# A decoder layer on one core: gate and up products in plain fp32, and batch 1's front work moved

## The diff under test

The gate and up products take the fp32 weights and activations as they are, one product for each half of the inner width in place of three passes; all splitting of weights and of x2 falls away. Batch 1's rank transposes move from the end of step 2 to step 1, into a bank of the shared order, and its ranks on VectorE from step 3 to step 1; its statistics move from step 5 to step 3, its x1 and q from steps 9 and 10 to 6 and 7, its q bands from 14 and 18 to 10 and 14. GpSimd computes batch 1's residual ahead of the first maxima. ScalarE spreads batch 1's router values before it copies v.

```diff
-SIDE = {0: (("k0", 1),), 1: (("k0", 2),), 2: (("k0", 3), ("q0", 1)), 3: (("k1", 0), ("q0", 2)),
-        4: (("k1", 1), ("k1", 2)), 5: (("k1", 3),), 8: (("q0", 3),), 9: (("x1T", 1),), 10: (("q1", 0),), 14: (("q1s", 0),),
-        18: (("q1s", 1),)}
+SIDE = {0: (("k0", 1),), 1: (("k0", 2), ("rank", 1)), 2: (("k0", 3), ("k1", 0)), 3: (("q0", 1), ("k1", 1)), 4: (("q0", 2), ("k1", 2)),
+        5: (("k1", 3),), 6: (("x1T", 1),), 7: (("q1", 0),), 8: (("q0", 3),), 10: (("q1s", 0),), 14: (("q1s", 1),)}
...
-        rank_bank = (e_bank[0], o_bank)
+        rank_bank = (e_bank[0], e_bank[(SLOT_OF[("rank", 1)] + 2) % E_BANKS])
...
-            def split_weights(i):
...
-                link(nc.gpsimd.tensor_copy(hi[:, e, :], w[:, e, :]))
-                nc.gpsimd.tensor_tensor(lo[:, e, :], w[:, e, :], hi[:, e, :].bitcast(F32), ALU.subtract).then_inc(w_lo, 1)
...
-            done = 0
             split_q(0)
+            residual_1()
             for g in range(B * SETS):
+                if g == 1:
+                    split_q(1)
                 max_parts(g)
                 if g == 0:
-                    residual_1()
                     power(1, TT).then_inc(rstd_ready, 1)
...
                 if g == 2:
-                    split_q(1)
...
-                for i in range(done, min(2 * FFNS, done + (0, 3, 3, 3, 3, 3, 3, 0)[g])):
-                    split_weights(i)
-                    done = i + 1
...
                 nc.scalar.copy(x2t[:, 1, :], e_bank[2][:, 0:T]).then_inc(x2t_ready, 1)
-                nc.scalar.copy(x2t_hi[:, 1, :], e_bank[2][:, 0:T]).then_inc(x2t_hi_ready, 1)
...
             k_band_of(0)
+            spread_weights(1)
             v_of(1)
...
-                if n == 0:
-                    spread_weights(1)
...
-            def split_x2t():
-
+            def copy_x2t():
                 src = chain_src("x2T", 0)
-                nc.vector.tensor_copy(x2t_hi[:, 0, :], src[:, 0:T]).then_inc(x2t_hi_ready, 1)
-                dve.wait_ge(x2t_hi_ready, 1)
-                nc.vector.tensor_tensor(x2t_lo[:, 0, :], src[:, 0:T], x2t_hi[:, 0, :].bitcast(F32),
-                                        ALU.subtract).then_inc(x2t_split, 1)
                 nc.vector.tensor_copy(x2t[:, 0, :], src[:, 0:T]).then_inc(x2t_ready, 1)
...
+                if n == 1:
+                    rank_rows(1)
                 if n == 3:
-                    rank_rows(1)
-                if n == 5:
                     dve.wait_ge(residual_ready, 1)
                     statistics_of(pre_ln, TT)
...
                 for c in range(IC):
-                    for k, (w, x) in enumerate(((hi, x2t_hi), (lo, x2t_hi), (hi, x2t_lo))):
-                        if k == 2:
-                            pe.wait_ge(x2t_split, b + 1)
-                        last = nc.tensor.matmul(dst[f % 2][:, T * c:T * c + T], w[:, e, P * c:P * c + P], x[:, b, :],
-                                                start=(k == 0), stop=(k == 2))
+                    last = nc.tensor.matmul(dst[f % 2][:, T * c:T * c + T], w[:, e, P * c:P * c + P], x2t[:, b, :],
+                                            start=True, stop=True)
                 last.then_inc(full, 1)
...
-                if n == 2:
-
-                    pe.wait_ge(v_ready, 2)
-                    spread_rows(1)
...
                     if n == FILLED[0]:
 
-                        pe.wait_ge(rank_done, 2)
+                        pe.wait_ge(v_ready, 2)
                     keep_busy(o_bank, 2)
```

More of the change, by code:

```diff
@@ L117, in decoder_layer @@
         wd_sb = sb("wd_sb", [P, FFNS, IC, D])
-        wg_hi, wg_lo, wu_hi, wu_lo = (sb(n, [P, FFNS, INNER], F32R) for n in ("wg_hi", "wg_lo", "wu_hi", "wu_lo"))
         ident = sb("ident", [P, P])
@@ L170, in decoder_layer @@
         x2t = sb("x2t", [P, B, T])
-        x2t_hi, x2t_lo = sb("x2t_hi", [P, B, T], F32R), sb("x2t_lo", [P, B, T], F32R)
         logits = sb("logits", [P, TT, EXPERTS])
@@ L229, in decoder_layer @@
         h_ready, ht_ready, attn_ready = sem("h_ready"), sem("ht_ready"), sem("attn_ready")
-        x2_ready, x2t_ready, x2t_hi_ready, x2t_split, logits_ready, e_neg_ready = (
-            sem(n) for n in ("x2_ready", "x2t_ready", "x2t_hi_ready", "x2t_split", "logits_ready", "e_neg_ready"))
-        w_lo = sem("w_lo")
+        x2_ready, x2t_ready, logits_ready, e_neg_ready = (sem(n) for n in ("x2_ready", "x2t_ready", "logits_ready", "e_neg_ready"))
         g_full, u_full, y_full = sem("g_full"), sem("u_full"), sem("y_full")
@@ L580, in _ @@
                     exps(unit_of(n))
-                if n == 0:
-                    spread_weights(1)
                 for item in SIDE.get(n, ()):
+                    if item[0] == "rank":
+                        continue
                     if item[0] == "x1T":
@@ L675, in rank_rows @@
                     dve.wait_ge(later_ready, 1)
-                dve.wait_ge(rw_rows, b + 1)
+                if b == 0:
+                    dve.wait_ge(rw_rows, 1)
+                else:
+                    dve.wait_ge(slot_full, SLOT_OF[("rank", 1)] + 1)
                 for t in range(TT):
@@ L888, in _ @@
             normalize(x2, pre_ln, 0, 1, x2_ready)
-            split_x2t()
+            copy_x2t()
             add_router_bias(0)
@@ L907, in _ @@
                     normalize(x2, pre_ln, TT, 2, x2_ready)
-                if n == CHAIN_AT[1][3]:
-                    x2_low()
                 if n == CHAIN_AT[1][4]:
@@ L967, in spread_rows @@
                     last = nc.tensor.transpose(rank_bank[b][:, P * t:P * t + P], rw_wide[:, TT * b + t, :], ident[:, :])
-                last.then_inc(rw_rows, 1)
+                return last
             def x1_transposed_into(dst, b):
@@ L985, in _ @@
             keep_busy(e_bank[2], 14)
-            spread_rows(0)
+            spread_rows(0).then_inc(rw_rows, 1)
             k_proj(0)
@@ L1045, in take_slot @@
                     else:
-                        freed, times = {"oT": (h_ready, 1), "hT": (ht_ready, 1), "attn": (attn_ready, 1),
+                        freed, times = {"rank": (rank_done, 2), "oT": (h_ready, 1), "hT": (ht_ready, 1), "attn": (attn_ready, 1),
                                         "x2T": (x2t_ready, 1), "router": (logits_ready, 1)}[kind]
@@ L1139, in router @@
                 pe.wait_ge(x2t_ready, b + 1)
-                if b == 1:
-                    pe.wait_ge(x2t_hi_ready, 2)
                 for t in range(TT):
@@ L1149, in up @@
                 b, e = divmod(f, FFNS)
[L1150 to L1155, removed]
+                w, name, dst, full, used = {"gate": (wg_sb, "wg", g_bank, g_full, silu_done),
+                                            "up": (wu_sb, "wu", u_bank, u_full, hidden_ready)}[part]
+                if f == 0:
+                    pe.wait_ge(ld[name], 16)
+                    if part == "gate":
+                        pe.wait_ge(maxima, STEPS_ATT)
+                pe.wait_ge(x2t_ready, b + 1)
                 if f >= 2:
@@ L1187, in side @@
                 dst = take_slot(item)
-                if kind in ("k0", "k1"):
+                if kind == "rank":
+                    last = spread_rows(1)
+                elif kind in ("k0", "k1"):
                     if n > 3:
```

## The program it belongs to

```python
# 1: a router ranks the rows; the upper half of the ranks take the mirrored row
output = output.at[barange, topk_index].set(x[barange, l - 1 - topk_index])
x = layernorm(x + output)
# 2: cross attention, 16 heads of width 8, over 512 context rows
x = layernorm(x + (softmax(q @ k.T / sqrt(8)) @ v) @ Wo + bo)
# 3: one shared and 8 routed experts of inner width 256, top 2 by sigmoid score
expert = lambda x, Wg, Wu, Wd: (silu(x @ Wg.T) * (x @ Wu.T)) @ Wd.T
out = expert(x, Wg_s, Wu_s, Wd_s)
for e in range(8):
    out = out + cw[..., e:e+1] * expert(x, Wg[e], Wu[e], Wd[e])
x = layernorm(x + out)
```

## Where the time went without the edit

| | |
|---|---|
| median of 3 runs | 121.64 us (121.59 to 122.12) |
| profiled execution: own time, span of the profile | 121.73 us, 120.0 us |
| TensorE busy | 112.8 us (94%) |
| VectorE busy | 92.0 us (77%) |
| ScalarE busy | 73.7 us (61%) |
| GpSimd busy | 51.4 us (43%) |
| chain that ended last: share of TensorE | 81% |
| of that, gate and up products (L1162) | 21% |
| of that, down products (L1179) | 11% |
| granted TensorE clock | 0.998 |

### One profiled run, no edit

How to read it: one execution, slowest core, us unless ns; L and a number is a source line. 1 busy time by engine, 2 the same in 40 slices (tenths; PEclk the granted TensorE clock), 3 DMA queues, 4 the chain that set the end, 5 groups by cost and what they waited for, 6 DMA issues and landing times.

```text
span 120.0 us, 2690 instructions
## 1 busy us (share of the span) xinstructions
PE 112.8 (94%) x982; PEld 86.4 (72%) x982; DVE 92.0 (77%) x194; ACT 73.7 (61%) x161; POOL 51.4 (43%) x105
## 2 busy tenths in 40 slices
PE   5998999899999999999999999999999999999920
PEld 5976756685455654655566577999999999999920
DVE  6599599987888888988852357975996799965672
ACT  0866685586988978988767573445465524645200
POOL 7952033489798938669302000222433204422211
PEclk9999999999999999999999999999999999999999
DMA  1847698000000000000000000000000000100001
GB/s 39 257 142 267 193 428 343 3 0 0 3 8 0 0 0 5 0 0 5 0 0 0 5 0 0 0 0 5 0 0 0 3 0 8 44 0 0 5 0 44
DMA packets 2877, 5.43 MB, mean 45 GB/s; under 512 B 432, under 2 KB 2224, under 8 KB 2480
## 3 DMA queue, kind: packets, MB, share of 16 engines
q1 hardware_dynamic: 2000, 4.40, 10.6%
q10 hardware_dynamic: 864, 0.85, 2.1%
HBM read 4.99 MB, written 0.26 MB: 44 GB/s over the span
## 4 chain that ended last, share of the span: by engine, by line
PE 81%; issue 5%; DVE 5%; DMA 4%; ACT 1%; POOLq 1%; POOL 1%; DVEq 0%
PE ring L1162 21%; PE o_bank L1086 15%; PE e_bank L1179 11%; PE ring L1028 9%; PE e_bank L1062 7%; DMA x_sb<-x_rows_dram 4%; PE e_bank L945 2%; PE e_bank L1071 2%; PE e_bank L928 2%; PE o_bank L928 1%; PE e_bank L946 1%; PE e_bank L950 1%; PE e_bank L1074 1%; PE e_bank L1123 1%; PE e_bank L982 1%
## 5 line engine op out<-in xcount | busy, mean ns | idle before, releaser
L876 DVE TENSOR_REDUCE neg_max<-ring 128x2 f32<-128x1024 f32 x32 | 38.2, 1222 | 6.0 <-PE ring L1028 5.8
L514 ACT ACTIVATE probs<-e_bank 128x512 f32<-128x512 f32 x64 | 34.3, 596 | 8.6 <-PE e_bank L1062 8.0
L407 POOL TENSOR_TENSOR x<-x,scaled 128x256 f32<-128x256 f32 x14 | 10.4, 744 | 30.7 <-ACT scaled L558 17.8
L1086 PE MATMUL o_bank<-probs,v_aug 128*32 128x256 f32 x256 | 20.2, 391 | 0.0
L1062 PE MATMUL e_bank<-q_max,k_band 32*128 32x256 f32 x128 | 18.8, 325 | 0.3 <-ACT q_max L505 0.3
L1179 PE MATMUL e_bank<-wd_sb,ctx_sb 128*128 128x128 f32 x140 | 18.3, 274 | 0.0
L1179 PEld LDWEIGHTS e_bank<-wd_sb,ctx_sb 128*128 128x128 f32 x140 | 17.0, 191 | 0.0
L1028 PE MATMUL ring<-k_band,q_band 32*128 32x512 f32 x64 | 16.0, 494 | 0.0
L818 DVE SCALAR_TENSOR_TENSOR silu<-tanh_sb,ring 128x512 f32<-128x512 f32 x18 | 12.3, 684 | 4.7 <-ACT tanh_sb L542 4.4
L826 DVE TENSOR_TENSOR ctx_sb<-ring,silu 128x512 f32<-128x512 f32 x18 | 12.4, 691 | 3.6 <-PE e_bank L1179 3.2
L558 ACT ACTIVATE scaled<-e_bank,weight 128x128 f32<-128x128 f32 x24 | 7.5, 366 | 11.8 <-PE e_bank L1179 11.8
(11 more groups left out here) (172 smaller groups left out, 203.6 us busy)
## 6 DMA issues: line engine op xcount, KB each, us to landing
wg_sb<-w_gate_dram SPq DMA_DIRECT2D x1, 1152.0 KB, 5.0
wu_sb<-w_up_dram SPq DMA_DIRECT2D x1, 1152.0 KB, 8.6
wd_sb<-w_down_dram SPq DMA_DIRECT2D x1, 1152.0 KB, 10.9
ctx_sb<-ctx_t_dram ACTq DMA_DIRECT2D x2, 256.0 KB, 5.5
flip_sb<-x_flip_dram SPq DMA_DIRECT2D x2, 128.0 KB, 5.1
x_sb<-x_rows_dram ACTq DMA_DIRECT2D x1, 128.0 KB, 4.3
x_sb<-x_rows_dram SPq DMA_DIRECT2D x1, 128.0 KB, 5.2
out_dram<-x SPq DMA_DIRECT2D x1, 128.0 KB, 1.8
```

Source lines behind the costliest of these rows:

```text
L407: nc.gpsimd.tensor_tensor(x2_b, x2_b, scaled[:, m % 2, :], ALU.add).then_inc(added, 1)
L514: nc.scalar.activation(probs[:, w % 3, 2 * jp + half, :, :], src[:, :].rearrange("p (c t) -> p c t", c=2), ACT.Exp, scale=SCALE).then_inc( ...
L876: nc.vector.tensor_reduce(neg_max[:, g, t, 2 * jp:2 * jp + 2], ring[n % 2][:, :, :], AX.X, ALU.max, negate=True).then_inc(maxima, 1)
L1086: last = nc.tensor.matmul(o_bank[32 * j:32 * j + 32, 0:T], v_aug[:, b, 2 * cp + cc, 4 * I_OF[s] + j, :], probs[:, w % 3, j, cc, :], start= ...
```

## Timing with the edit

Change in run time: +4.5%.

The changed kernel takes 127.37 us (126.91 to 127.57, four runs) against 121.73 us (121.59 to 122.12, four runs: the three above and one more) for the kernel before: 1.0452 times the time, 95% interval 1.0412 to 1.0493. It is slower, as forecast, but by 5.6 us where 3.7 were forecast, and the time lies outside the range.

What follows compares the result with a forecast made beforehand. The prediction took TensorE to bound the expert stage, where the change acts most. From 121.64 us, plus 4.3 us for the expert products and minus 0.6 us at the front, it forecast 125.3 us, range 124.0 to 126.5.

Steps and rivals of the forecast that it cites:

- the side: Whole kernel: the change makes it slower, given a chance of 0.91.
- TensorE is the limit in the expert stage: Expert stage: TensorE is busy without a gap and the chain of waits runs through its products from expert to expert.
- The term of 0.22 to 0.29 us more in a round: Expert rounds: four plain products at 1.72 us replace twelve passes at 1.50 us; sixteen rounds add 3.5 to 4.6 us.
- The price of a plain product: Gate and up products: one plain fp32 product of 256 columns runs as two records and occupies TensorE for 0.43 us.
- the split of the old round: Old expert round of 2.31 us: twelve split passes take 1.50 us and the down product's eight records 0.81 us.
- The forecast's upper figure: Expert rounds: 0.29 us more per round if the slow first pass (0.21 us) is paid again in another form.
- the sum went by the middle: Expert stage: sixteen rounds at 3.5 to 4.6 us and the early experts' 0.2 us were taken as plus 4.3 us.
- The two early experts: First two experts, counted apart from the sixteen rounds: about 0.2 us more together.
- The gain of 0.6 us at the front: Front: batch 1's x1 transposes and q product move to filler steps, saving waits, switches and one filler: minus 0.6 us.
- The rival: Expert rounds: weight loads set a record's pace, eight records take 0.94 us, time near 112 us; faster was given 0.05.

## Afterwards

### Why the forecast had the side right and the size wrong

The main cause of the measured time: TensorE paces the expert stage, and a plain fp32 product costs it more there than the three float32r passes that it replaces. In a steady round four plain products cost 1.73 us and the twelve passes 1.42 us, beside a down product of 0.89 us in both kernels; a round grew from 2.31 to 2.62 us, 0.31 us, eighteen times over with the first two experts: 5.6 us. In the profiled executions the stretches that hold these products grew by 0.68 and 4.82 us. With the plain products alone, and the front as it was, the kernel took 127.14 us, 1.0448 times the kernel before (1.0425 to 1.0471); with all of the change it takes 1.0452 times (1.0412 to 1.0493). That is shown, not argued. That the columns set the price of a plain product is shown too: with the same products on half the columns eight records (four products) cost 0.89 in place of 1.73 us. Why a plain product costs what it does for its columns isn't shown by a run.

The Trainium skill ("FP8 and Floating Point Precision", section "TensorE Precision Notes") says that true fp32 takes four passes through the array and that a reduced form reads four bytes and truncates them. The trace neither shows four passes nor speaks against them: a plain product is two records of 0.217 us each for 256 columns, so 0.433 us, which is 3.7 times the 0.118 us of one float32r pass, more than the three that the split takes. The page gives no times and doesn't name float32r.

Point by point:

- That TensorE is the limit in the expert stage, and that the products lengthen its path, held. It is busy for 42.00 of the 42 us from 74 to 116 us after the change, and 19.6 us less work on GpSimd brought nothing that can be seen. The side was thus right by its reason and not by luck.
- The term of 0.22 to 0.29 us more in a round was the first step that failed, by size: 0.31 us was measured. The price of a plain product was right (0.43 us forecast, 0.433 measured). What failed was the split of the old round, 0.81 us for the down product and 1.50 us for the passes, read from the starts of rows. At the change from plain to float32r records the first pass starts early and lasts longer (0.36 us where the others last 0.28), so by starts it seems to cost 0.21 us and the down product too little. With plain records on both sides the same down product shows 0.89 us, and the chain of the kernel before, which goes by ends, already had 0.89 us for it and 1.42 us for the passes. So 0.08 us of the down product stood in the price of the passes, which the change takes away, and the saving was put 0.08 us too high. The forecast's upper figure allowed for that, but 0.21 less 0.12 us on top of 0.22 makes 0.31, not 0.29, and the sum went by the middle: 4.1 us for sixteen rounds, where the rounds and the end gave 4.82 us.
- The two early experts, forecast at about 0.2 us together, failed as well: 0.67 us. They run the same products, and each pays the same difference of 0.31 us and little more; there was no reason to price them lower: by the forecast's own term two experts are 0.44 to 0.58 us. The switch from the attention products to theirs costs much the same before and after (1.56 and 1.61 us before, 1.92 us after, each 0.14 to 0.19 us above the price in a steady round).
- The gain of 0.6 us at the front, where batch 1's work moves to steps with filler products and waits, switches and one filler were to be saved, failed: with the moved front work alone the kernel took 121.71 us against 121.70, 0.9996 times (0.9984 to 1.0007). The transposes of batch 1's x1 and its q product cost 0.37 and 0.63 us in the new steps as in the old, to the hundredth. The six fillers stayed, and moving work gained nothing; the stretch from step 0 to the transposes of batch 0's x2 went from 51.94 to 51.89 us. One filler did fall away: TensorE is busy for 0.16 us less in that stretch (51.44 to 51.28 us), and its idle time grew from 0.50 to 0.61 us, which took most of it back.
- The start of step 0, 0.35 us later in the profiled execution, was in no term. It is no part of the order's effect: the kernel with the plain products and the old front starts late too (14.13 us), and the one with the new order alone doesn't (13.66 us). Nor does it belong to the change: the changed kernel without its six fillers, and with its products on half the columns, has the same front up to there and starts at 13.93 and 13.64 us. In the two latest executions GpSimd's sum of x and its mirrored rows began 0.01 and 0.03 us behind VectorE's second row product, and the product took 0.81 and 0.83 us and ended 0.08 us after the sum; in the four others the sum began 0.05 to 0.12 us behind and the product took 0.27 to 0.28 us. So the start varies between executions of the same front, and the two engines' order there is part of it. How one holds up the other isn't shown.
- The rival, that a plain record keeps 0.12 us whatever its width, fell: a record of 256 columns took 0.217 us, one of 128 columns 0.111 us.

In the profiled executions the misses are 0.7 (rounds), 0.5 (early experts), 0.55 (front) and 0.35 us (start), all in one direction: 2.1 us, the difference between the 5.8 us by which the span grew and the 3.7 us that were forecast. The median of 127.37 us lies 2.07 us above the forecast; how much of the start is in it isn't known.

### What to carry to other kernels

Price a round from start to start over the whole period, and price each part by a neighbourhood in which records of its own kind follow it; a split at a change of type can shift time from one part to the other, 0.08 us of a round of 2.31 us here. The chain, which goes by ends, and the timeline's starts check each other: where they disagree, the split is in doubt. In this kernel TensorE paces the stretches that were changed: moving its work to other steps gained nothing, taking work off the other engines gained nothing that can be seen, and only what it does itself counted. Three float32r passes were then cheaper than one plain fp32 product of 256 columns (0.35 against 0.43 us), with the split's work on engines that had time for it.

### What the runs showed of the hardware

Six filler products of 0.22 us each, whose results nobody reads, held the clock: in the profiled execution without them, TensorE's records still fill 2.00 of 2.00 us from 24 to 26 and from 26 to 28 us, yet the granted clock reads 0.92 in the second stretch and 0.50 from 28 to 32 us, and is back at 1.00 from 36 us on. The kernel then took 129.0 us or more in place of 127.4. A full busy share did not mean a full clock here: the four products of transposed scores in step 7 stretch over 0.98 us without the fillers and 0.59 us with them, and count as busy throughout.

For 256 columns half of a plain record is 0.108 us (0.217 us in two), and a float32r record is 0.118 us. That a plain record is two passes is an inference: the profile shows two records a product, and no row shows passes. The Trainium skill ("TensorE: Matmul & The Clock Gate", section "Back-to-back issue gap") gives N / 2.4 + 2.5 ns for the isolated gap between two matmuls of N columns at full clock; by it the estimate for 256 columns is 109 ns. Half a plain record is close to that, and a float32r record is 9 ns longer. TensorE's weight loads fill 36.91 of the 37 us from 74 to 111 us before the change and 38.41 of the 42 us from 74 to 116 us after it, which would be a reason; no run here tests it.
